# One chunk less of look-ahead for a gated state-space block, with new helper orders, an unrolled scan and another tail

## The chip, the cores and the metric

One core of a Trainium2 chip. The metric is the device time of one execution in microseconds (us), median of several runs.

## What is computed

The input x is 8 sequences of 512 steps with 256 features; everything is float32.

```python
xr, gate = jnp.split(x @ W_in.T, 2, axis=-1)
xr = xr + t_emb[:, None, :]
xc = jax.lax.conv_general_dilated(...) + b_conv
...
xc = jax.nn.silu(xc)
xn = (xc - mu) / jnp.sqrt(var + 1e-05) * ln_g + ln_b
Bm, Cm, dt = jnp.split(xn @ W_xproj.T, 3, axis=-1)
dt = jnp.tanh(dt @ W_dt.T + b_dt) * 0.01
Ad = 1.0 + dt * (-jnp.tanh(A_log))
Bd = Bm * jnp.minimum(jnp.linalg.norm(xn, axis=-1, keepdims=True), 1.0)
h = jnp.clip(h * ad[:, :, None] + bd[:, :, None] * xt[:, None, :], -10.0, 10.0)
yt = jnp.einsum('bd,bdh->bh', ct, h)
y = ys + D * xn
x = x + y * jax.nn.silu(gate) @ W_out.T
```

The inner width is 512 channels, the state has 16 rows per sequence. The line with `h` is a recurrence over the 512 steps.

## The kernel before, in words

Time is cut into 32 chunks of 16 steps. A chunk has 8 sequences times 16 steps = 128 rows, so every matrix of a chunk fills the 128 partitions. The state h of all 8 sequences times 16 state rows is one 128x512 tile; a ring of 8 such tiles holds the last 8 steps.

**VectorE (DVE)** runs the recurrence and little else. A step is four instructions: `scan_pre` (pre = h*ad + v) for each half of 256 channels, then `scan_clip` for each half. After step 2 of a chunk `gated` multiplies the finished y of the chunk before by the gate (`yg`). Chunks 0 to 3 and 28 to 31 stand in the program one after the other; chunks 4 to 27 are a hardware loop (`Fori`) of 12 rounds of two chunks.

The term v of a step comes from two sources. For steps 0 to 3 it lies in the PSUM banks pv0 to pv3, made by `step_products` on TensorE. For steps 4 to 15 (12 a chunk) the normalized rows xn are stored to DRAM (`store_scratch`), come back spread over 128 partitions (`load_xv`, 12 loads of 256 KB) and are scaled in place by ScalarE (`scale_v`, 12 times a chunk).

**TensorE (PE)** does for each chunk `project` (input projection), `conv` with four taps (n = 0 to 3), `turn_xhat` and `turn_back` (transposes), `token_coef` and `row_coef` (B, C and dt), `step_products`, `skip` and four `y_group` (r = 0 to 3, each of which reads four finished steps of h), `gate`, `turn_y` and `project_out`. `y_group(r)` waits for step 4r+3 of the scan, and frees four slots of the ring of h.

**ScalarE (ACT)** evacuates PSUM and does all activations: `window`, `conv_silu`, `row_mean`, `row_variance`, `normal`, `xn_by_channel`, `square`, `xn_by_token`, `spread_tokens` (8 instructions), `row_coef_out`, `round_weights`, `gate_silu`, `y_by_channel`, `output`, and the 12 `scale_v`. **GpSimd (POOL)** takes small roots (`norm_root`, `cap_root`), makes the decay `ad` (`decay`) and, with `spread_rows`, the weights `cw` of `y_group`. **SyncE (SP)** issues all DMAs.

Each engine's order is written out by hand: `window` (PE), `steps` (ACT), `roots` (POOL) and `pair` (SP) say what is done beside chunk c of the scan. Before the change a chunk passes through four stages: beside scan chunk c, PE projects chunk c+4, convolves c+3, turns c+2 (up to xn) and finishes the coefficients and products of c+1. So xn of chunk c+2 is stored beside chunk c, and its loads come one chunk later. Before the first chunk and beside it another order, written out singly, fills this pipeline (`conv(0, 1, ...)`, `project(0, 2)` and so on). The semaphores are named by what they tell of: s_xn (xn made), s_v (step scaled), s_v0 (products in PSUM), s_zx, s_blk, s_bc, s_cw (coefficients), s_yg (y_group done).

Of the kernel before, what the change touches and what calls it, by code (L numbers as in the profile page):

```python
# [25 lines left out]
DI, NS = 512, 16  # L26
# [35 lines left out]
def build(nc, d):  # L62
    with ExitStack() as ctx:
# [68 lines left out]
        bc = [sb(f"bc{j}", [128, 2, T]) for j in range(2)]  # L132
# [18 lines left out]
        Z, BLK, OUT = slice(0, 48), 64, slice(0, 256)  # L151
# [83 lines left out]
        def _(sp):  # L235
# [74 lines left out]
            load_xt(0, 3)  # L310
            store_scratch(0, 0)
            load_xv(0, 0)
            store_scratch(0, 1)
# [12 lines left out]
        def _(pe):  # L326
            def project(i, k):
# [4 lines left out]
                if from_chunk(i, k, 4):  # L332
                    pe.wait_ge(s_sg, num(i, k, 1, -3))
# [56 lines left out]
            def step_products(i, k, waits_xn=True):  # L390
# [4 lines left out]
                if waits_xn:  # L395
                    pe.wait_ge(s_xn, num(i, k, 1, 2))
# [10 lines left out]
            def skip(i, k):  # L407

                if from_chunk(i, k, 2):
                    pe.wait_ge(s_ygs, num(i, k, 1, -1))  # L410
                elif from_chunk(i, k, 1):
                    pe.wait_ge(s_xn, 3)
# [27 lines left out]
            def turn_y(i, k, last=False):  # L440
                pe.wait_ge(s_ygs, num(i, k, 1, 1))
                if not last:
                    pe.wait_ge(s_pre[1], num(i, k, T, T + 3))
# [4 lines left out]
            def project_out(i, k, last=False):  # L448
                pe.wait_ge(s_yts, num(i, k, 1, 1))
                if from_chunk(i, k, 1):  # L450
                    pe.wait_ge(s_fin, num(i, k))
                if not last:
                    pe.wait_ge(s_pre[1], num(i, k, T, T + 4))
                for kt in range(KT):
                    pe.matmul(pv[3][:, OUT][:, 128 * kt:128 * kt + 128], xtb[k % 2][:, kt, :], ident[:, :],  # L455
                              start=(kt == 0), stop=False)
                for m in range(MT):
                    mm = pe.matmul(pv[3][:, OUT], ygT[:, m, :], wout[:, m, :], start=False, stop=(m == MT - 1))  # L458
                mm.then_inc(s_o, 1)

            def window(i, k, c):
                if c >= 1:
                    y_group(i, k - 1, 3)
                if c + 2 < NCH:
                    turn_xhat(i, k + 2, pv[0])
                if c + 1 < NCH:
                    token_coef(i, k + 1)
                skip(i, k)
                if c + 3 < NCH:
                    conv(i, k + 3, 0)  # L470
# [5 lines left out]
                if c + 2 < NCH:  # L476
                    turn_back(i, k + 2, pv[0])
                if c + 3 < NCH:
                    conv(i, k + 3, 1)
                if c >= 1:  # L480
                    project_out(i, k - 1)
                y_group(i, k, 1)
                if c + 3 < NCH:
                    conv(i, k + 3, 2)
                    conv(i, k + 3, 3)
                gate(i, k, min(4, NCH - c))
                y_group(i, k, 2)
                if c + 1 < NCH:
                    step_products(i, k + 1, c + 2 < NCH)
                if c + 4 < NCH:  # L490
                    project(i, k + 4)
# [29 lines left out]
            step_products(0, 0, False)  # L521
# [3 lines left out]
            project(0, 2)  # L525
            turn_xhat(0, 1, py[1])
            conv(0, 2, 0)
            turn_back(0, 1, py[1])
            token_coef(0, 1)
            conv(0, 2, 1)  # L530
            pe.wait_ge(s_dd, 1)
            skip(0, 0)
            y_group(0, 0, 0)
            row_coef(0, 1)
            conv(0, 2, 2)
            conv(0, 2, 3)
            step_products(0, 1, False)
            project(0, 3)
            y_group(0, 0, 1)
            turn_xhat(0, 2, py[1])  # L540
            pe.wait_ge(s_later, LATER)
            gate(0, 0, 4)
            turn_back(0, 2, py[1])
            y_group(0, 0, 2)
            for n in range(TAPS):
                conv(0, 3, n)
            project(0, 4)
# [111 lines left out]
        def _(act):  # L659
# [74 lines left out]
            def row_coef_out(i, k):  # L734
# [3 lines left out]
                if from_chunk(i, k, 2):  # L738
                    act.wait_ge(s_cw, num(i, k, 1, -1))
                    act.wait_ge(s_v, num(i, k, COPIED, -COPIED))  # L740
                act.activation(th[:, :], pv[1][:, BLK + 2 * T:BLK + 3 * T], ACT.Tanh, bias=bdt).then_inc(s_th, 1)  # L741
                act.activation(bc[k % 2][:, :, :].rearrange("p n t -> p (n t)"), pv[1][:, BLK:BLK + 2 * T], ACT.Copy  # L742
                               ).then_inc(s_bc, 1)
# [9 lines left out]
            def scale_v(i, k, s):  # L753
# [5 lines left out]
                act.activation(xv[j][:, n, :], xv[j][:, n, :], ACT.Copy, scale=bc[j][:, 0, s:s + 1]).then_inc(s_v, 1)  # L759
# [19 lines left out]
            def steps(i, k, c):  # L779
                if c + 2 < NCH:  # L780
                    normal(i, k + 2)
                if c + 3 < NCH:
                    window(i, k + 3)
                if c >= 1:
                    scale_v(i, k, 5)
                if c + 1 < NCH:
                    spread_tokens(i, k + 1)
                if c >= 1:
                    scale_v(i, k, 6)
                if c + 2 < NCH:  # L790
                    xn_by_channel(i, k + 2, pv[0])
                if c >= 1:
                    scale_v(i, k, 7)
                    y_by_channel(i, k - 1)
                scale_v(i, k, 8)
                if c + 1 < NCH:
                    row_coef_out(i, k + 1)
                    round_weights(i, k + 1)
                if c + 2 < NCH:
                    square(i, k + 2, pv[0])  # L800
                scale_v(i, k, 9)
                scale_v(i, k, 10)
                if c + 2 < NCH:
                    xn_by_token(i, k + 2, pv[0])
                scale_v(i, k, 11)
                if c >= 1:
                    output(i, k - 1)
                scale_v(i, k, 12)
                scale_v(i, k, 13)
                if c + 3 < NCH:  # L810
                    conv_silu(i, k + 3)
                    row_mean(i, k + 3)
                    row_variance(i, k + 3)
                scale_v(i, k, 14)
                scale_v(i, k, 15)
                gate_silu(i, k)
                if c + 1 < NCH:
                    scale_v(i, k + 1, 4)

# [4 lines left out]
            act.wait_ge(s_zero, 1)  # L824
# [47 lines left out]
            xn_by_channel(0, 2, py[1])
            scale_v(0, 0, 14)
            scale_v(0, 0, 15)
            square(0, 2, py[1])
            gate_silu(0, 0)
            scale_v(0, 1, 4)
            xn_by_token(0, 2, py[1])
            conv_silu(0, 3)
            row_mean(0, 3)  # L880
            row_variance(0, 3)
# [6 lines left out]
            y_by_channel(15, 1)  # L888
# [4 lines left out]
        def _(pool):  # L893
# [31 lines left out]
            def spread_rows(i, k):  # L925

                pool.wait_ge(s_bc, num(i, k, 1, 1))
                if from_chunk(i, k, 2):
                    pool.wait_ge(s_yg, num(i, k, 4, -4))
                pool.tensor_tensor(cw[k % 2][:, :, 0:128].rearrange("p r (q n) -> p r q n", q=4)[:, :, :, 0:NB],  # L930
                                   bcast(bc[k % 2][:, 1, :].rearrange("p (r q) -> p r q", r=4), 3, NB),
# [97 lines left out]
```

## Time and profile before

| | us |
|---|---|
| median of 3 runs (lowest, highest) | 697.72 (696.37, 698.58) |
| the profiled execution, its own time | 698.05 |
| span of its trace | 696.2 |
| DVE busy | 655.2 (94%) |
| PE busy | 642.3 (92%) |
| ACT busy | 542.7 (78%) |
| POOL busy | 119.3 (17%) |
| DMA: bytes, mean rate | 123.93 MB, 178 GB/s |

Busy times are sums over instructions of one engine; the span is from the first to the last instruction. Rows of a timeline give start, duration of the merged group (the next one may begin before it ends, so paces are read from start to start), engine, line, operation, tiles and count, and in brackets the idle time before it and who ended it.

### The profile page before, as it was taken

What the parts mean: (1) busy time and instruction counts of PE and PEld (TensorE: products, weight loads), DVE (VectorE), ACT (ScalarE), POOL (GpSimd) and SP (SyncE); (2) the same over time, 40 slices, a digit from 0 to 9 for tenths busy, and PEclk for the clock granted to TensorE, in tenths of its full rate; (3) what the DMA queues carried; (4) which work ended last, traced back from release to release, by engine and by line L of the source; (5) the groups of instructions that cost most, each with busy time, mean ns of one, the idle gap of its engine ahead of it and who ended that gap; (6) DMA issues with size and microseconds to landing.
All of it is one profiled execution on the core that took longest, in us unless ns stands there. A gap on an engine that the chain in (4) does not pass through costs nothing.

```text
span 696.2 us, 17194 instructions
## 1 busy us (share of the span) xinstructions
PE 642.3 (92%) x4465; PEld 424.0 (61%) x4465; DVE 655.2 (94%) x2113; ACT 542.7 (78%) x1345; POOL 119.3 (17%) x229
## 2 busy tenths in 40 slices
PE   8799999999999999999999999999999999987965
PEld 6667666666665666666566666656666665643532
DVE  5557999999999999999999999999999999999993
ACT  4577888987878798787879878787988878887550
POOL 0112133111111121111112111111211111132100
PEclk9989999999999999999999999999999999999795
DMA  5489986767787666778867677786667778667500
GB/s 142 138 215 231 232 211 172 208 169 185 188 211 198 176 183 173 181 188 211 205 169 185 172 180 191 208 207 175 182 167 183 193 203 218 166 163 179 144 8 8
DMA packets 75051, 123.93 MB, mean 178 GB/s; under 512 B 8544, under 2 KB 21112, under 8 KB 75016
## 3 DMA queue, kind: packets, MB, share of 16 engines
q1 hardware_dynamic: 75024, 123.62, 69.0%
q8 instruction: 11, 0.18, 0.1%
q14 instruction: 16, 0.13, 0.1%
HBM read 110.97 MB, written 12.58 MB: 177 GB/s over the span
## 4 chain that ended last, share of the span: by engine, by line
DVE 66%; issue 22%; PE 2%; ACT 2%; DVEq 0%; POOL 0%; ACTq 0%; POOLq 0%
DVE pre L571 43%; DVE h L579 22%; DVE yg L587 1%; PE pv L458 1%; ACT xv L759 1%; PE py L425 0%; PE pv L455 0%; ACT zx L730 0%; ACT xnT L711 0%; PE pv L445 0%; PE pv L380 0%; ACT xh L704 0%; DVEq L651 0%; ACT ygT L771 0%; PE pv L363 0%
## 5 line engine op out<-in xcount | busy, mean ns | idle before, releaser
L571 DVE SCALAR_TENSOR_TENSOR pre<-h,ad,xv 128x256 f32<-128x256 f32 x768 | 338.1, 480 | 11.1 <-ACT xv L759 10.9
L759 ACT ACTIVATE xv<-xv,bc 128x512 f32<-128x512 f32 x384 | 272.9, 747 | 0.0
L579 DVE TENSOR_SCALAR h<-pre 128x256 f32<-128x256 f32 x1024 | 254.7, 290 | 0.1
L425 PE MATMUL py<-h,cw 128*32 128x512 f32 x1024 | 138.2, 612 | 23.7 <-DVE h L579 23.6
L347 PEld LDWEIGHTS pc<-diag,xr 128*128 128x128 f32 x1024 | 122.6, 193 | 26.7 <-issue 25.1
L347 PE MATMUL pc<-diag,xr 128*128 128x128 f32 x1024 | 134.1, 280 | 1.4 <-ACT xr L670 1.2
L571 DVE SCALAR_TENSOR_TENSOR pre<-h,ad,pv 128x256 f32<-128x256 f32 x256 | 110.8, 473 | 5.7 <-issue 3.2
L730 ACT ACTIVATE zx<-pv,cols 128x48 f32<-128x48 f32 x248 | 52.5, 364 | 62.8 <-PE pv L380 62.8
L923 POOL TENSOR_SCALAR ad<-th,acol 128x16 f32<-128x16 f32 x32 | 18.6, 581 | 348.0 <-ACT th L741 338.7
L336 PEld LDWEIGHTS pg<-xt,win 128*128 128x128 f32 x512 | 59.7, 191 | 23.2 <-issue 22.5
L336 PE MATMUL pg<-xt,win 128*128 128x128 f32 x512 | 65.3, 281 | 0.5 <-ACT sg L765 0.5
L425 PEld LDWEIGHTS py<-h,cw 128*32 128x32 f32 x1024 | 20.4, 108 | 73.6 <-DVE h L579 60.4
L458 PE MATMUL pv<-wout,ygT 128*128 128x256 f32 x256 | 64.4, 397 | 0.0
L437 PE MATMUL pg<-win,xtb 128*128 128x512 f32 x128 | 60.6, 594 | 0.4 <-ACT xr L670 0.4
L458 PEld LDWEIGHTS pv<-wout,ygT 128*128 128x128 f32 x256 | 49.0, 202 | 5.9
L380 PE MATMUL pv<-wx,xnT 128*128 128x48 f32 x256 | 35.9, 285 | 12.4 <-DVE pre L571 12.4
L711 ACT ACTIVATE xnT<-pv,cols 128x128 f32<-128x128 f32 x118 | 45.9, 515 | 0.8 <-PE py L363 0.8
L380 PEld LDWEIGHTS pv<-wx,xnT 128*128 128x128 f32 x256 | 32.4, 199 | 19.7 <-DVE pre L571 15.9
L386 PEld LDWEIGHTS pv<-cols,zx 128*128 128x128 f32 x192 | 24.4, 195 | 26.8 <-issue 26.8
L667 ACT ACTIVATE xr<-pg 128x512 f32<-128x512 f32 x32 | 19.1, 596 | 25.5 <-PE pg L336 25.5
L414 PE MATMUL py<-ddiag,xnT 128*128 128x128 f32 x256 | 37.3, 291 | 0.0
L403 PE MATMUL pv<-xn,w 32*128 32x512 f32 x256 | 36.5, 639 | 0.5 <-ACT bc L742 0.5
(81 smaller groups left out, 658.0 us busy)
## 6 DMA issues: line engine op xcount, KB each, us to landing
xv<-xn_scratch SPq DMA_DIRECT2D x384, 256.0 KB, 4.8
xn_scratch<-xn SPq DMA_DIRECT2D x32, 256.0 KB, 2.1
xt<-in_xT SPq DMA_DIRECT2D x32, 128.0 KB, 2.1
xtb<-in_xT SPq DMA_DIRECT2D x32, 128.0 KB, 2.1
out<-fin SPq DMA_DIRECT2D x32, 128.0 KB, 1.7
win<-in_w_in SPq DMA_DIRECT2D x2, 512.0 KB, 5.1
wout<-in_w_out SPq DMA_DIRECT2D x1, 512.0 KB, 6.5
rows<-in_rows SPq DMA_DIRECT2D x1, 100.0 KB
```

Of the source, the lines that this page charges most:

```text
L336: mm = pe.matmul(pg[:, 128 * m:128 * m + 128], win[:, kt, 128 * m:128 * m + 128], xt[k % 2][:, kt, :], start=(m == 0 and kt == 0), stop=(m ...
L347: pe.matmul(pc[:, 128 * m:128 * m + 128], xr[k % 2][:, m, 32 * n:32 * n + 128], diag[:, n, m, :], start=(n == 0 and m == 0), stop=False)
L380: mm = pe.matmul(pv[1][:, Z], xnT[k % 2][:, m, :], wx[:, m, :], start=(m == 0), stop=(m == MT - 1))
L414: mm = pe.matmul(py[k % 2][:, 128 * m:128 * m + 128], xnT[k % 2][:, m, :], ddiag[:, m, :], start=(m == 0), stop=False)
L425: mm = pe.matmul(py[k % 2][32 * q:32 * q + 32, :], c_of[:, 128 * r + 32 * q:128 * r + 32 * q + 32], h[:, (4 * r + q) % 8, :], start=False, ...
L437: mm = pe.matmul(pg[:, :], xtb[k % 2][:, kt, :], win[:, kt, DI:], start=(kt == 0), stop=(kt == KT - 1))
L458: mm = pe.matmul(pv[3][:, OUT], ygT[:, m, :], wout[:, m, :], start=False, stop=(m == MT - 1))
L571: dve.scalar_tensor_tensor(out=pre[:, half], in0=h[:, (s - 1) % 8, half], scalar=ad[k % 2][:, s:s + 1], in1=v[:, half], op0=ALU.mult, op1= ...
L579: dve.tensor_scalar(h[:, s % 8, half], pre[:, half], -CLIP, CLIP, ALU.max, ALU.min).then_inc(s_h[e], 1)
L711: made = act.activation(xnT[k % 2][:, m, :], bank[:, 128 * m:128 * m + 128], ACT.Identity, scale=gain[:, m:m + 1], bias=beta[:, m:m + 1])
L730: made = act.activation(zx[:, :, :, b], pv[1][:, Z].rearrange("p (n s) -> p n s", n=3), ACT.Copy, scale=rowmask[:, b:b + 1])
L759: act.activation(xv[j][:, n, :], xv[j][:, n, :], ACT.Copy, scale=bc[j][:, 0, s:s + 1]).then_inc(s_v, 1)
```

## The change

- **Look-ahead.** Beside scan chunk c, PE now projects c+3, convolves c+2, and does all of turning, coefficients and products for c+1. SP stores xn of chunk c+1 and loads it back at once.
- **cw.** `spread_rows` on POOL is gone. TensorE transposes the C coefficients (one transpose in place of one of three `row_coef` matmuls) and ACT copies them out of PSUM into `cw`.
- **Orders** of PE, ACT, POOL and SP beside a chunk, and of the first chunk, are new.
- **Scan.** DVE's loop is written out: all 32 chunks stand in the program.
- **Tail.** The last `gated`, `turn_y` and the copy to ygT go in halves of 256 channels; `residual` stands ahead of the last y_group; `filler` matmuls, whose result nobody reads, stand beside the last chunk (2) and before its last y_group (3).

```diff
@@ SP pair @@
-                    if c + 4 < NCH:
-                        load_xt(i, k + 4)
+                    if c + 3 < NCH:
+                        load_xt(i, k + 3)
                     if c + 1 < NCH:
+                        store_scratch(i, k + 1)
                         load_xv(i, k + 1)
                         load_back(i, k + 1)
-                    if c + 2 < NCH:
-                        store_scratch(i, k + 2)
...
@@ PE @@
             def row_coef(i, k):
                 pe.wait_ge(s_zx, num(i, k, 1, 1))
-                for n in range(3):
-                    mm = pe.matmul(pv[1][:, BLK + T * n:BLK + T * n + T], zx[:, n, :, :].rearrange("p s b -> p (s b)"),
-                                   tsel, start=True, stop=True)
+                for n, kind in enumerate((0, 2)):
+                    pe.matmul(pv[1][:, BLK + T * n:BLK + T * n + T], zx[:, kind, :, :].rearrange("p s b -> p (s b)"),
+                              tsel, start=True, stop=True)
+                mm = pe.transpose(pv[1][:, TURNED], zx[:, 1, :, :].rearrange("p s b -> p (s b)"), ident[:, :])
                 mm.then_inc(s_blk, 1)
...
+            def filler(bank, n):
+
+                for j in range(n):
+                    pe.matmul(bank[:, :], diag[:, 0, 0, :], win[:, 0, 0:DI], start=True, stop=True)
...
+            residual(15, 1)
+            filler(pc, 3)
             y_group(15, 1, 3)
-            turn_y(15, 1, last=True)
-            project_out(15, 1, last=True)
+            for e in range(2):
+                last_turn(15, 1, e)
+            for e in range(2):
+                last_out(15, 1, e)
@@ DVE @@
-            pair(0, 0)
-            pair(1, 1)
-            with dve.Fori(MAIN.start, MAIN.stop) as i:
-                pair(i)
-            pair(14, 14)
-            pair(15, 15)
-            gated(15, 1)
+            for i in range(NCH // 2):
+                pair(i, i)
...
+            for e in range(2):
+                half = slice(256 * e, 256 * e + 256)
+                dve.tensor_tensor(yg[:, half], py[1][:, half], sg[:, half], ALU.mult).then_inc(s_ygs, 1)
@@ ACT row_coef_out @@
-                act.activation(bc[k % 2][:, :, :].rearrange("p n t -> p (n t)"), pv[1][:, BLK:BLK + 2 * T], ACT.Copy
-                               ).then_inc(s_bc, 1)
+                act.activation(bc[k % 2][:, :], pv[1][:, BLK:BLK + T], ACT.Copy).then_inc(s_bc, 1)
+                if from_chunk(i, k, 2):
+                    act.wait_ge(s_yg, num(i, k, 4, -4))
+                act.activation(cw[k % 2][:, :, 0:128].rearrange("p r (q n) -> p r q n", q=4)[:, :, :, 0:NB],
+                               pv[1][:, TURNED].rearrange("p (q r n) -> p r q n", q=4, r=4), ACT.Copy).then_inc(s_cw, 1)
@@ POOL roots @@
                 if c + 1 < NCH:
+                    cap_root(i, k + 1)
                     decay(i, k + 1)
                 if c + 2 < NCH:
-                    cap_root(i, k + 2)
-                if c + 1 < NCH:
-                    spread_rows(i, k + 1)
-                if c + 3 < NCH:
-                    norm_root(i, k + 3)
+                    norm_root(i, k + 2)
```

**PE, from the last y_group of a chunk to the first of the next**, before the loop; in the names 0 and 1 are the chunk's parity. Before:

```order
L425 MATMUL py0<-h,cw0 32x512 x4
L363 MATMUL pv0<-ident,xh 128x128 x4
L380 MATMUL pv1<-wx,xnT0 128x48 x4
L414 MATMUL py1<-ddiag,xnT1 128x128 x4
L347 MATMUL pc<-diag,xr0 128x128 x4
L445 MATMUL pv2<-ident,yg 128x128 x4
L425 MATMUL py1<-h,cw1 32x512 x4
```

Now:

```order
L420 MATMUL py0<-h,cw0 32x512 x4
L360 MATMUL pv0<-ident,xh 128x128 x4
L409 MATMUL py1<-ddiag,xnT1 128x128 x4
L344 MATMUL pc<-diag,xr1 128x128 x4
L439 MATMUL pv2<-ident,yg 128x128 x4
L369 MATMUL pv0<-ident,xnT0 128x128 x4
L377 MATMUL pv1<-wx,xnT0 128x48 x4
L344 MATMUL pc<-diag,xr1 128x128 x4
L420 MATMUL py1<-h,cw1 32x512 x4
```

`turn_y` (on yg) now stands ahead of `turn_back` and `token_coef` of the next chunk, and both of these ahead of the first y_group.

**ACT, from conv_silu (xc) to the gate (sg)**, in the loop. Before:

```order
L678 ACTIVATE xc,msum<-pc 128x512
L684 ACTIVATE nmu<-msum 128x1
L690 ACTIVATE sqv,vsum<-xc,nmu 128x512
L759 ACTIVATE xv1<-xv1,bc1 128x512 x2
L765 ACTIVATE sg<-pg 128x512
```

Now:

```order
L695 ACTIVATE xc,msum<-pc 128x512
L778 ACTIVATE xv1<-xv1,bc1 128x512
L701 ACTIVATE nmu<-msum 128x1
L756 REGISTER_ALU
L757 ACTIVATE th<-pv1,cols 128x16
L758 ACTIVATE bc0<-pv1 128x16
L760 REGISTER_ALU
L761 ACTIVATE cw0<-pv1 128x4x4x8
L707 ACTIVATE sqv,vsum<-xc,nmu 128x512
L769 ACTIVATE w0<-zx,cols 128x128
L778 ACTIVATE xv1<-xv1,bc1 128x512
L784 ACTIVATE sg<-pg 128x512
```

The coefficients of the next chunk (th, bc, cw, w0) now leave PSUM here, near the chunk's end; before they left it in the first half.

**SP, between two bursts of loads**, in the loop. Before:

```order
L271 DMA xtb1<-in_xT 128x256
L248 ISA
L248 DMA xn_scratch<-xn0 128x512
L277 ISA
L277 DMA out_0<-fin1 128x256
L241 ISA
L241 DMA xt1<-in_xT 128x256
L50 ISA
L262 ISA
L262 DMA xv0<-xn_scratch 128x1x512
```

Now:

```order
L271 DMA xtb1<-in_xT 128x256
L277 ISA
L277 DMA out_0<-fin1 128x256
L241 ISA
L241 DMA xt0<-in_xT 128x256
L248 ISA
L248 DMA xn_scratch<-xn0 128x512
L50 ISA
L262 ISA
L262 DMA xv0<-xn_scratch 128x1x512
```

The rows look alike, but the stored chunk is another: before, the store was of the chunk after the one whose loads follow; now the loads follow their own store.

## Rows read from the trace of the kernel before

**Rows 1.** Busy time per engine, and the chain that ended last, by engine
```profile
PE 642.3 (92%) x4465; PEld 424.0 (61%) x4465; DVE 655.2 (94%) x2113; ACT 542.7 (78%) x1345; POOL 119.3 (17%) x229
DVE 66%; issue 22%; PE 2%; ACT 2%; DVEq 0%; POOL 0%; ACTq 0%; POOLq 0%
```

**Rows 2.** Timeline of DVE: first steps of loop chunks, gated, first steps of written-out chunks
```profile
300.44 0.87 DVE L571 SCALAR_TENSOR_TENSOR pre<-h,ad,pv 128x256 f32<-128x256 f32 x2
...
304.01 0.68 DVE L587 TENSOR_TENSOR yg<-py,sg 128x512 f32<-128x512 f32 x1
...
320.88 0.87 DVE L571 SCALAR_TENSOR_TENSOR pre<-h,ad,pv 128x256 f32<-128x256 f32 x2 [0.29 <-issue]
...
340.98 0.87 DVE L571 SCALAR_TENSOR_TENSOR pre<-h,ad,pv 128x256 f32<-128x256 f32 x2
...
644.12 0.87 DVE L571 SCALAR_TENSOR_TENSOR pre<-h,ad,pv 128x256 f32<-128x256 f32 x2
...
664.00 0.87 DVE L571 SCALAR_TENSOR_TENSOR pre<-h,ad,pv 128x256 f32<-128x256 f32 x2
```

**Rows 3.** Timelines of DVE and POOL: step 10 of chunks 29 and 31; spread_rows
```profile
636.77 1.03 DVE L571 SCALAR_TENSOR_TENSOR pre<-h,ad,xv 128x256 f32<-128x256 f32 x2
...
676.53 0.87 DVE L571 SCALAR_TENSOR_TENSOR pre<-h,ad,xv 128x256 f32<-128x256 f32 x2
...
636.04 1.08 POOL L930 TENSOR_TENSOR cw<-bc,cols 128x128 f32<-128x128 f32 x1
...
311.52 0.48 POOL L930 TENSOR_TENSOR cw<-bc,cols 128x128 f32<-128x128 f32 x1
```

**Rows 4.** Timeline of PE in one loop chunk: its two waits, and the next chunk's
```profile
300.56 1.07 PE L425 MATMUL py<-h,cw 128*32 128x512 f32 x8 [0.38 <-DVE h L579]
...
302.55 1.09 PE L380 MATMUL pv<-wx,xnT 128*128 128x48 f32 x8 [0.34 <-DVE pre L571]
...
320.65 1.06 PE L425 MATMUL py<-h,cw 128*32 128x512 f32 x8 [0.37 <-DVE h L579]
```

**Rows 5.** Waits between 298 and 340 us (two chunks); ACT's timeline around xn
```profile
ACT zx L730 <- PE pv L380: 4.1, 2, 2.3
...
ACT xr L667 <- PE pg L336: 1.9, 2, 1.0
...
309.94 1.43 ACT L759 ACTIVATE xv<-xv,bc 128x512 f32<-128x512 f32 x2
311.58 0.69 ACT L721 ACTIVATE xn<-pv,ncap 128x512 f32<-128x512 f32 x1 [0.21 <-POOL ncap L915]
```

**Rows 6.** Store to landing; landing of chunk 0's first load, then its last
```profile
xn_scratch<-xn SPq DMA_DIRECT2D x32, 256.0 KB, 2.1
...
DMA to landing us min/median/max: 3.5/3.5/3.5
...
DMA to landing us min/median/max: 7.7/7.7/7.7
```

**Rows 7.** Starts of chunks 0, 1, 2 on DVE; PE's wait; window 32:40 (PE, PEld, DVE, ACT, POOL, PEclk, DMA)
```profile
25.18 0.87 DVE L571 SCALAR_TENSOR_TENSOR pre<-h,ad,pv 128x256 f32<-128x256 f32 x2 [2.47 <-PE pv L403]
...
54.05 0.87 DVE L571 SCALAR_TENSOR_TENSOR pre<-h,ad,pv 128x256 f32<-128x256 f32 x2
...
78.05 0.87 DVE L571 SCALAR_TENSOR_TENSOR pre<-h,ad,pv 128x256 f32<-128x256 f32 x2
...
31.01 0.66 PE L363 MATMUL py<-ident,xh 128*128 128x128 f32 x4 [2.91 <-ACT xh L704]
...
32.00:40.00 8.00, 7.19 (x42) 6.36 (x40) 4.75 (x17) 6.52 (x20) 0.79 (x2) 0.57 0.99 239
```

**Rows 8.** The chain of waits after the last step: start, us, what
```profile
683.84 1.98 PE py L425 x8
...
685.84 0.70 DVE yg L587
...
689.61 3.43 PE pv L458 x8
```

More of the change, by code:

```diff
@@ L131, in build @@
         th = sb("th", [128, T])
-        bc = [sb(f"bc{j}", [128, 2, T]) for j in range(2)]
+        bc = [sb(f"bc{j}", [128, T]) for j in range(2)]
         ad = [sb(f"ad{j}", [128, T]) for j in range(2)]
@@ L438, in gate, with turn_y @@
                 mm.then_inc(s_gate, 1)
-            def turn_y(i, k, last=False):
+            def turn_y(i, k):
                 pe.wait_ge(s_ygs, num(i, k, 1, 1))
-                if not last:
-                    pe.wait_ge(s_pre[1], num(i, k, T, T + 3))
+                pe.wait_ge(s_pre[1], num(i, k, T, T + 3))
                 for m in range(MT):
@@ L459, in project_out, with last_turn, last_out @@
                 mm.then_inc(s_o, 1)
+            def filler(bank, n):
+                for j in range(n):
+                    pe.matmul(bank[:, :], diag[:, 0, 0, :], win[:, 0, 0:DI], start=True, stop=True)
+            def last_turn(i, k, e):
+                pe.wait_ge(s_ygs, num(i, k, 1, e + 1))
+                for m in range(2 * e, 2 * e + 2):
+                    mm = pe.transpose(pv[2 - 2 * e][:, 128 * m:128 * m + 128], yg[:, 128 * m:128 * m + 128], ident[:, :])
+                mm.then_inc(s_yt, 1)
+            def last_out(i, k, e):
+                pe.wait_ge(s_yts, num(i, k, 1, e + 1))
+                for m in range(2 * e, 2 * e + 2):
+                    mm = pe.matmul(pv[3][:, OUT], ygT[:, m, :], wout[:, m, :], start=False, stop=(m == MT - 1))
+                if e == 1:
+                    mm.then_inc(s_o, 1)
             def window(i, k, c):
@@ L463, in window @@
                     y_group(i, k - 1, 3)
+                if c + 1 < NCH:
+                    turn_xhat(i, k + 1, pv[0])
+                skip(i, k)
                 if c + 2 < NCH:
[L465 to L470 removed]
+                    conv(i, k + 2, 0)
                 if c >= 1:
                     turn_y(i, k - 1)
[L473 removed]
+                if c + 1 < NCH:
+                    turn_back(i, k + 1, pv[0])
+                    token_coef(i, k + 1)
+                if c + 2 < NCH:
+                    conv(i, k + 2, 1)
+                y_group(i, k, 0)
+                if c + 2 < NCH:
+                    conv(i, k + 2, 2)
+                if c >= 1:
+                    project_out(i, k - 1)
+                if c + 2 < NCH:
+                    conv(i, k + 2, 3)
                 if c + 1 < NCH:
                     row_coef(i, k + 1)
[L476 to L481, printed above, removed]
                 y_group(i, k, 1)
[L483 to L486, printed above, removed]
+                gate(i, k, min(3, NCH - c))
+                if c == NCH - 1:
+                    filler(pc, 2)
                 y_group(i, k, 2)
                 if c + 1 < NCH:
[L489 to L491 removed]
+                    step_products(i, k + 1)
+                if c + 3 < NCH:
+                    project(i, k + 3)
             def pair(i, fixed=None):
@@ L520, in _ @@
             row_coef(0, 0)
-            step_products(0, 0, False)
             pe.wait_ge(s_parts, 96)
@@ L524, in _ @@
             conv(0, 1, 3)
[L525 to L530, printed above, removed]
+            step_products(0, 0)
             pe.wait_ge(s_dd, 1)
             skip(0, 0)
+            project(0, 2)
+            turn_xhat(0, 1, pv[0])
             y_group(0, 0, 0)
+            turn_back(0, 1, pv[0])
+            token_coef(0, 1)
+            for n in range(TAPS):
+                conv(0, 2, n)
             row_coef(0, 1)
-            conv(0, 2, 2)
-            conv(0, 2, 3)
-            step_products(0, 1, False)
-            project(0, 3)
[L539 to L547, printed above, removed]
+            y_group(0, 0, 1)
+            y_group(0, 0, 2)
+            pe.wait_ge(s_later, LATER)
+            gate(0, 0, 3)
+            step_products(0, 1)
+            project(0, 3)
             window(0, 1, 1)
@@ L818, in steps @@
                     scale_v(i, k + 1, 4)
+                if c + 2 < NCH:
+                    normal(i, k + 2)
             def pair(i, fixed=None):
@@ L887, in _ @@
             pair(15, 15)
-            y_by_channel(15, 1)
+            act.wait_ge(s_o, NCH - 1)
+            for e in range(2):
+                act.wait_ge(s_yt, NCH + e)
+                act.activation(ygT[:, 2 * e:2 * e + 2, :].rearrange("p m n -> p (m n)"),
+                               pv[2 - 2 * e][:, 256 * e:256 * e + 256], ACT.Copy).then_inc(s_yts, 1)
             output(15, 1)
@@ L954, in _ @@
             decay(0, 0)
-            pool.wait_ge(s_zero, 3)
-            spread_rows(0, 0)
             norm_root(0, 1)
-            cap_root(0, 1)
-            decay(0, 1)
-            spread_rows(0, 1)
-            norm_root(0, 2)
-            cap_root(0, 2)
-            norm_root(0, 3)
+            roots(0, 0, 0)
             roots(0, 1, 1)
```

139 lines of the change are left out of this document (61 added, 78 removed).

## The prediction
> **What bounds the kernel now.** I read the busy times first: DVE 94%, PE 92% [rows 1]; the chain that ended last runs over DVE, with PE and ACT at 2% each. Then DVE's timeline [rows 2]. The reader should see one pace there: steps follow each other without idle time. A pair of loop chunks takes 340.98 - 300.44 = 40.54 us, 20.27 a chunk, and the back edge of the loop is one idle of 0.29. A written-out chunk takes 664.00 - 644.12 = 19.88. Same instructions, same tiles, so the loop's registers and branch cost 0.39 a chunk. Next [rows 3]: step 10 of chunk 29 takes 1.03 for a pair that takes 0.87 in chunk 31; over the first lies `spread_rows` on POOL (636.04, 1.08 long), beside the second nothing. In the chunks of both kinds the long step sits where `spread_rows` runs. I put 0.16 a chunk on it.
>
> Then the helpers, because they are nearly full too. PE comes round in 320.65 - 300.56 = 20.09, with waits of 0.37 and 0.34 [rows 4]; its work is 19.4 a chunk by the waits shown, and about 19.2 if read from start to start. ACT waits 4.1 + 1.9 in two chunks, and 0.5 in smaller ones (40.54 - 6.5 = 34.0), so it works 17.0 a chunk [rows 2, 5]. The head: chunk 0 lasts 54.05 - 25.18 = 28.9 and chunk 1 24.0, against 19.9 [rows 7]. The tail: from 683.84 to the end of the span, 696.2, is 12.4, of which PE's projection is 3.43 [rows 8].
>
> **The change, part by part.**
>
> *Written-out scan.* 24 chunks go from 20.27 to 19.88: 9.4 us off, all of it on the path [rows 2].
>
> *No spread_rows.* 29 chunks (2 to 30) lose 0.16 each: 4.6 off [rows 3]. The bounds are 0 (if something else lengthens that step) and 0.24, the excess of the loop's long step. In its place ACT gets one strided copy of 128 columns (0.3 taken; a whole `xn` of 512 is 0.69 [rows 5], so 0.15 to 0.7) and PE swaps a matmul pair for a transpose, about 0.1 less. ACT is then at 17.3, PE at 19.1 to 19.3, both still under 19.72.
>
> Here a rule speaks against a small figure. POOL's `spread_rows` and the scan overlap for 1.08, yet DVE loses only 0.16; the same instruction takes 0.48 in the loop, where DVE has gaps between instructions [rows 3]. The Trainium skill, page "SBUF — State Buffer", section "Who interferes with whom", says that a DVE and a GpSimd instruction that need the shared port pair exclude each other for a whole instruction. By it removal would free 0.48 to 1.08 a chunk, 15 to 33 us; the trace agrees that they disturb each other, but not on that size for DVE, so the sum keeps 0.16. What I do take from the rows is that POOL is slower beside a gapless scan, about twice. Six small POOL instructions a chunk remain, and `normal` now waits for three of them: some 0.6 us later than a loop chunk of before would suggest. ACT has 2.4 a chunk to cover that.
>
> *The shorter look-ahead.* Zero is taken off and added, if every helper stays inside 19.72. I walked one chunk from its start T. `gated` ends at T + 4.2 (304.01 + 0.68 - 300.44) [rows 2]; PE's y_group, turn_xhat, skip and conv(0) are done at about T + 3.5, so PE's spare time gathers as one wait of 0.4 to 0.6 ahead of `turn_y`. After it comes unbroken work until the next `turn_y`, 19.1 to 19.3 later. `step_products` of the next chunk ends at about T + 18.0, 1.7 before DVE wants it. ACT made xn at T + 11.1 before (311.58 - 300.44) [rows 2, 5]; the new order has one scale_v more ahead of it, and `normal` and the coefficient copies less, so xn is done at about T + 11.1 again, but now it is that of chunk c+1. Its store is issued 0.3 later, takes 2.1, and the first load lands 3.5 after that [rows 6]: T + 17.0, just as ACT comes to scale_v(k+1, 4). The later loads have more room: the last lands 7.7 after its issue in the busiest burst [rows 6], near T + 29, and is scaled at T + 35.
>
> So the closed round is: xn, 5.9 to the landing, then 11.3 of ACT's work (17.3 less what lies between xn and that scale) until the next xn. That is 17.2, and 2.5 of cover in 19.72. If the cover is gone, ACT is late, then xnT, then PE's `turn_back`, and last DVE's step 0.
>
> *Head.* The first `step_products` moves behind conv(0, 1, 3): DVE starts 0.4 later, 25.6. Chunk 0 has no `gated`: 16 steps are 19.1. ACT no longer carries the preparation of chunks 2 and 3 beside chunk 0; walking its new list, scale_v 4 is done 0.35 after DVE wants it, steps 6 and 15 lose 0.2 together, and the others are in time. PE had an idle time of 2.91 at 28 to 31, and in the stretch 32 to 40 the granted clock was 0.57, mostly the lower level of 1.2 GHz [rows 7]. The new order idles as long there, in three pieces. With the same clock, four convs and a y_group come late for step 12: 1.65. With the full clock: nothing. I take the low clock, since the row before shows it. Chunk 1 starts at 25.6 + 19.1 + 0.55 + 1.65 = 46.9 (45.2 to 49), and since its v is stored at about 39.3 and landed by 46, chunk 1 takes 19.7. Chunk 2 starts at 66.6 in place of 78.05: 11.4 off.
>
> *Tail.* y_group, half-size gated, transposes, copy and projections overlap. At full clock the end of the projection comes 3.9 after the last step and at the low clock some 6.7, against 693.04 - 683.84 = 9.2 [rows 8]; fin and the last store (3.2) stay. That is 5 or 2.5 off; the fillers keep PE busy ahead of it, so I take 4. Should they run at the low clock they end after the last step and give back up to 2.
>
> *Sum.* 9.4 + 4.6 + 11.4 + 4 = 29.4 off the profiled execution's own 698.05 (span 696.2 and 1.85 around it): 668.6. The median of the runs lies 0.3 lower: **668**.
>
> **Rivals.**
>
> *B, a helper sets the pace.* PE has only 0.4 to 0.6 a chunk. If one more wait that was covered appears, for example step_products for `w0` (ACT's round_weights ends at T + 15.9, PE wants it at 16.9), PE goes round in 20.0 and DVE waits 0.3 a chunk. For it: PE's 92%, and the coefficient copies that now stand late on ACT. Against: each such wait has 0.9 or more. 668 + 30 x 0.3 = 677.
>
> *C, the loads come late: slower.* The cover of 2.5 is used up when store plus first load take over 8.4. From 9.4 on a chunk costs 1 us more and the kernel is no faster than before. Rows: the worst landing is 7.7, with 2.1 and 0.3 that is 10.1 [rows 6], a round of 21.4, 1.7 more for 30 chunks: 719. For it: today these loads are issued a whole chunk ahead, and the cover falls to a tenth. Against: 7.7 was the last of twelve queued loads, and the store now falls in a pause between bursts.
>
> *D, the long scan stalls on its own code.* 24 chunks more of instructions must be fetched. The four written-out chunks at the end show no idle time at all [rows 2], and four chunks in a row are an eighth of the new scan. If each of some 7 further fetches cost 0.8: 674. The Trainium skill, page "Runtime: NRT & Kernel Launch", section "Instruction fetch mechanics", holds sequential code to be mostly hidden and taken branches to be the risk, which is against D.
>
> *E, the change does not do what it says.* Another POOL instruction meets the scan in its place (cap_root and decay move) and the pace stays 19.88: 668 + 5 = 673.
>
> **How the numbers follow.** Forecast 0.62 (own range 663 to 672: full clock in head and tail, or neither), B 0.18, E 0.11, D 0.04, C 0.05. The range takes in B, D and E with some room: 661 to 682. Measurements of this kernel can tell 0.3% (2 us) from no change. Faster 0.95, same 0.01, slower 0.04; the last two are C.
>
> **What would show it.** Right: DVE's chunks from start to start 19.7 everywhere and no idle "issue"; no L930; chunk 2 starting near 66; PE's largest repeated wait ahead of `turn_y`, 0.4 to 0.6, released by DVE yg; ACT's scale_v(k+1, 4) with little or no wait for a DMA; y_group's last start near 658. B: a repeated DVE wait ahead of step 0 for PE pv, or ahead of step 12 for PE's y_group. C: ACT xv waiting for a DMA landing over 2 us each chunk. E: a 1.03 pair once a chunk. Wrong altogether if the chunks' pace is above 20.

## The result, and the profile after

The changed kernel takes 666.86 us (median of 4 runs, 666.28 to 667.13) against 697.42 (also 4 runs, 696.37 to 698.58): a ratio of 0.956, 95% interval 0.9543 to 0.9578. The forecast was 668, its range 661 to 682. The profiled execution takes 667.13 with a span of 665.4.

Busy times and the chain that ended last, from the profile's page of the changed kernel:

```profile
PE 626.5 (94%) x4443; PEld 419.9 (63%) x4443; DVE 643.6 (97%) x2114; ACT 544.9 (82%) x1378; POOL 126.0 (19%) x197
...
DVE 77%; issue 8%; PE 7%; ACT 4%; DMA 3%; SPq 0%; POOL 0%; ACTq 0%; DVEq 0%; POOLq 0%
```

DVE is busier by share and shorter in sum: 643.6 against 655.2 [rows 1]. With the loop back and `spread_rows` still away (e1, below) it is 647.7, so 4.1 of the 11.6 go with the loop, whose instructions are a little longer each, and 7.5 with `spread_rows`.

DVE's timeline of the changed kernel, the first steps of chunks 0, 1, 2 and of three chunks in the middle, and `gated`:

```profile
26.81 0.87 DVE L587 SCALAR_TENSOR_TENSOR pre<-h,ad,pv 128x256 f32<-128x256 f32 x2 [2.91 <-PE pv L400]
...
46.28 0.87 DVE L587 SCALAR_TENSOR_TENSOR pre<-h,ad,pv 128x256 f32<-128x256 f32 x2
...
66.00 0.87 DVE L587 SCALAR_TENSOR_TENSOR pre<-h,ad,pv 128x256 f32<-128x256 f32 x2
...
302.63 0.87 DVE L587 SCALAR_TENSOR_TENSOR pre<-h,ad,pv 128x256 f32<-128x256 f32 x2
...
306.20 0.68 DVE L603 TENSOR_TENSOR yg<-py,sg 128x512 f32<-128x512 f32 x1
...
322.50 0.87 DVE L587 SCALAR_TENSOR_TENSOR pre<-h,ad,pv 128x256 f32<-128x256 f32 x2
...
342.23 0.87 DVE L587 SCALAR_TENSOR_TENSOR pre<-h,ad,pv 128x256 f32<-128x256 f32 x2
```

No chunk after chunk 0 begins with an idle time. 342.23 - 322.50 = 19.73; of the 31 distances between chunk starts 28 are 19.71 to 19.73, two are 19.87 and 19.88 (322.50 - 302.63 is one), and the first, chunk 0 without `gated`, is 19.47. Chunk 2 starts 12.05 earlier than in [rows 7].

What the head lost before is in DVE's timeline of the kernel before, chunk 0: three of its waits for ACT's `scale_v`.

```profile
31.67 0.88 DVE L571 SCALAR_TENSOR_TENSOR pre<-h,ad,xv 128x256 f32<-128x256 f32 x2 [1.66 <-ACT xv L759]
...
38.70 0.88 DVE L571 SCALAR_TENSOR_TENSOR pre<-h,ad,xv 128x256 f32<-128x256 f32 x2 [3.13 <-ACT xv L759]
...
45.89 0.88 DVE L571 SCALAR_TENSOR_TENSOR pre<-h,ad,xv 128x256 f32<-128x256 f32 x2 [3.51 <-ACT xv L759]
```

From 25 to 78 us DVE waited 10.9 for `scale_v` and 1.8 for a y_group; in the changed kernel, from 26 to 66, it waits 0.3 for `scale_v`.

The helpers beside chunk 14 (T = 302.63), timelines of PE and ACT:

```profile
302.94 1.06 PE L420 MATMUL py<-h,cw 128*32 128x512 f32 x8
303.93 0.66 PE L360 MATMUL pv<-ident,xh 128*128 128x128 f32 x4
304.42 1.06 PE L409 MATMUL py<-ddiag,xnT 128*128 128x128 f32 x8
305.32 1.06 PE L344 MATMUL pc<-diag,xr 128*128 128x128 f32 x8
307.01 0.65 PE L439 MATMUL pv<-ident,yg 128*128 128x128 f32 x4 [0.64 <-DVE yg L603]
...
319.60 1.14 PE L400 MATMUL pv<-xn,w 32*128 32x512 f32 x8
```

```profile
313.20 0.74 ACT L738 ACTIVATE xn<-pv,ncap 128x512 f32<-128x512 f32 x1
...
320.03 0.72 ACT L778 ACTIVATE xv<-xv,bc 128x512 f32<-128x512 f32 x1 [0.73 <-DMA xv<-xn_scratch]
```

PE waits once a chunk, 0.64 for `gated`, in place of twice [rows 4]. `step_products` is over at 320.7, T + 18.0. ACT has xn at T + 11.3, and scales step 4 of the next chunk at T + 17.4, having waited 0.73 for its load (0.2 to 1.4 over the chunks). That wait is new: before, the load had landed a chunk earlier.

The chain of waits after the last step, of the changed kernel (y_group, half `gated`, transposes, copy, projection, fin):

```profile
658.03 1.11 PE py L420 x8
...
659.26 0.43 DVE yg L672
...
659.74 0.45 PE pv L467 x2
...
660.27 0.39 ACT ygT L906
...
660.71 2.01 PE pv L474 x8
...
662.74 0.38 ACT fin L796
```

From y_group's start to the end of the span it is 7.4, against 12.4 [rows 8]: PE pv is 2.01 for eight matmul passes where it was 3.43.

| term | forecast | measured (profiled executions) |
|---|---|---|
| chunks 2 to 31 (scan and spread_rows) | 14.0 | 605.8 - 592.0 = 13.8 |
| head, start of chunk 2 | 11.4 | 12.05 |
| tail | 4 | 5.0 |
| sum | 29.4 | 30.9 (698.05 - 667.13) |

### The profile page after: what moved, and what is told of

Same layout as the page of the kernel before. It is cut to its first block, busy times and chain, and to the rows that moved or that the text cites. A ratio compares the mean times of both kernels' runs of the same rounds, so it can differ in the third digit from the quotient of the medians.

```text
span 665.4 us, 16647 instructions
## 1 busy us (share of the span) xinstructions
PE 626.5 (94%) x4443; PEld 419.9 (63%) x4443; DVE 643.6 (97%) x2114; ACT 544.9 (82%) x1378; POOL 126.0 (19%) x197
## 4 chain that ended last, share of the span: by engine, by line
DVE 77%; issue 8%; PE 7%; ACT 4%; DMA 3%; SPq 0%; POOL 0%; ACTq 0%; DVEq 0%; POOLq 0%
DVE pre L587 50%; DVE h L595 25%; DVE yg L603 3%; ACT xv L778 2%; DMA xv<-xn_scratch 2%; PE pc L344 1%; DMA xn_scratch<-xn 1%; PE py L518 1%; PE pg L333 1%; PE py L420 1%; ACT zx L747 1%; ACT xn L738 0%; ACT xnT L728 0%; PE pv L369 0%; PE pv L474 0%
## 5 line engine op out<-in xcount | busy, mean ns | idle before, releaser
L595 DVE TENSOR_SCALAR h<-pre 128x256 f32<-128x256 f32 x1024 | 249.2, 285 | 0.0
L420 PE MATMUL py<-h,cw 128*32 128x512 f32 x1024 | 136.9, 607 | 11.3 <-DVE h L595 11.2
L344 PEld LDWEIGHTS pc<-diag,xr 128*128 128x128 f32 x1024 | 126.2, 192 | 27.6 <-issue 25.7
L344 PE MATMUL pc<-diag,xr 128*128 128x128 f32 x1024 | 139.5, 280 | 1.4 <-ACT xr L687 1.2
L942 POOL TENSOR_SCALAR ad<-th,acol 128x16 f32<-128x16 f32 x32 | 33.0, 1032 | 204.9 <-ACT th L757 166.2
L728 ACT ACTIVATE xnT<-pv,cols 128x128 f32<-128x128 f32 x126 | 47.5, 457 | 17.4 <-PE pv L360 16.6
L930 POOL TENSOR_SCALAR sscap<-ss 128x1 f32<-128x1 f32 x32 | 10.8, 338 | 267.7 <-ACT sqn L713 267.7
L455 PE MATMUL pv<-wout,ygT 128*128 128x256 f32 x248 | 58.7, 379 | 0.0
L432 PEld LDWEIGHTS pg<-win,xtb 128*128 128x128 f32 x128 | 21.7, 189 | 42.1 <-issue 42.1
L455 PEld LDWEIGHTS pv<-wout,ygT 128*128 128x128 f32 x248 | 44.8, 190 | 4.8
L713 ACT ACTIVATE sqn<-pv 128x512 f32<-128x512 f32 x32 | 19.1, 598 | 24.0 <-PE pv L369 24.0
L439 PE MATMUL pv<-ident,yg 128*128 128x128 f32 x124 | 20.1, 285 | 19.6 <-DVE yg L603 19.6
```

Of the source, the lines that this page charges most:

```text
L344: pe.matmul(pc[:, 128 * m:128 * m + 128], xr[k % 2][:, m, 32 * n:32 * n + 128], diag[:, n, m, :], start=(n == 0 and m == 0), stop=False)
L420: mm = pe.matmul(py[k % 2][32 * q:32 * q + 32, :], c_of[:, 128 * r + 32 * q:128 * r + 32 * q + 32], h[:, (4 * r + q) % 8, :], start=False, ...
L432: mm = pe.matmul(pg[:, :], xtb[k % 2][:, kt, :], win[:, kt, DI:], start=(kt == 0), stop=(kt == KT - 1))
L595: dve.tensor_scalar(h[:, s % 8, half], pre[:, half], -CLIP, CLIP, ALU.max, ALU.min).then_inc(s_h[e], 1)
L728: made = act.activation(xnT[k % 2][:, m, :], bank[:, 128 * m:128 * m + 128], ACT.Identity, scale=gain[:, m:m + 1], bias=beta[:, m:m + 1])
L942: pool.tensor_scalar(ad[k % 2][:, :], th[:, :], acol[:, 0:1], 1.0, ALU.mult, ALU.add).then_inc(s_ad, 1)
```

## The experiments

Ratios are to the kernel before, run on the same chip in the same turn (its medians: 698.07 for e1, e2, e3 and e9, 697.72 for e4 to e7, 696.60 for e8 and e10 to e12). "Over" is the difference of medians to the changed kernel's 666.86. The intervals of the ratios are 0.9 to 3.2 us to either side, so a difference of 1 or 2 us between medians shows nothing by itself; a stretch of a trace is what carries such a reading.

**e1, DVE's loop back in the changed kernel.**

```diff
-            for i in range(NCH // 2):
-                pair(i, i)
+            pair(0, 0)
+            pair(1, 1)
+            with dve.Fori(MAIN.start, MAIN.stop) as i:
+                pair(i)
+            pair(14, 14)
+            pair(15, 15)
```

> The changed kernel with one part undone: VectorE's chunks 4 to 27 are a hardware loop again. Theory (the written-out scan gives 0.39 us for each of 24 chunks, all on the path): 666.9 + 9.4 = 676, and DVE's chunk starts 19.95 and 20.3 apart in turn inside the loop, 19.72 outside it. Rival (the pace of 19.72 is set by PE or ACT, and DVE's gain is partly hidden): under 672, and the chunks in the loop stay near 19.9.

675.07 us (ratio 0.9677, 0.9654 to 0.9699), 8.2 over the changed kernel. Inside the loop the chunks are 19.86 and 20.21 apart in turn, 20.04 on average, outside 19.72: 0.31 a chunk, 7.6 in all. The theory holds, with a smaller figure: without `spread_rows` the loop costs 0.31, not 0.39. In the trace the loop adds 3.2 of idle time that waits for nothing shown (the back edge, 0.29 to 0.34 a round) and 4.1 of DVE's busy time. This run also showed that the head has two forms. Its chunk 0 lasted 21.02:

```profile
25.74 0.87 DVE L587 SCALAR_TENSOR_TENSOR pre<-h,ad,pv 128x256 f32<-128x256 f32 x2 [2.91 <-PE pv L400]
33.27 0.88 DVE L587 SCALAR_TENSOR_TENSOR pre<-h,ad,xv 128x256 f32<-128x256 f32 x2 [0.30 <-ACT xv L782]
42.74 0.49 DVE L595 TENSOR_SCALAR h<-pre 128x256 f32<-128x256 f32 x2 [1.42 <-PE py L420]
```

The last row is step 12's clip, waiting for a y_group. The window of 32 to 40 us, first of this kernel and then of the changed one (columns: PE, PEld, DVE, ACT, POOL, PEclk, DMA share, GB/s), tells why:

```profile
32.00:40.00 8.00, 7.39 (x38) 7.39 (x39) 7.70 (x26) 7.50 (x20) 1.71 (x2) 0.57 1.07 247
```

```profile
32.00:40.00 8.00, 7.23 (x66) 5.78 (x58) 7.75 (x27) 8.00 (x23) 1.72 (x2) 1.00 1.07 246
```

At a granted clock of 0.57, mostly 1.2 GHz, PE gets through 38 matmul passes in the time in which it gets through 66 at 1.00 (2.4 GHz). This part of the program is the same in both kernels; the clock differs from one execution to the next.

**e2, the written-out scan alone in the kernel before** (the same edit, the other way round).

> The kernel before with one part of the change alone: the scan written out. Theory: 24 x 0.39 = 9.4 us off, 697.4 - 9.4 = 688, chunks 19.88 apart with a long step once a chunk (spread_rows is still there). Rival (the old helper order cannot follow the faster scan): PE in the way, chunks near 20.1, 692 to 694.

688.92 us (ratio 0.9891, 0.9856 to 0.9926): 9.1 off, as the theory said, though not all of it is the scan. Chunks are 19.88 to 19.95 apart, but for three of 20.0 to 20.1. In the profiled execution (687.92, so 10.1 off) the stretch from chunk 2 to chunk 31 is 577.6 long where it was 586.0, 8.4 less; the other 1.8 lie in the head, where the granted clock from 32 to 40 us was 1.00 and had been 0.57. The old orders follow the faster scan.

**e3, spread_rows back on POOL in the changed kernel**: three `row_coef` matmuls, no `cw` copy on ACT, `step_products` does not wait for cw.

```diff
+                    spread_rows(i, k + 1)
...
-                act.activation(cw[k % 2][:, :, 0:128].rearrange("p r (q n) -> p r q n", q=4)[:, :, :, 0:NB],
-                               pv[1][:, TURNED].rearrange("p (q r n) -> p r q n", q=4, r=4), ACT.Copy).then_inc(s_cw, 1)
```

> The changed kernel with one part undone: cw is made by spread_rows on POOL again, row_coef is three matmuls, ACT copies no cw. Theory (spread_rows costs the scan 0.16 a chunk): 666.9 + 30 x 0.16 = 671.7, with one pair of scan instructions of 1.03 in each chunk. Rival (the port is held for the whole instruction): 0.5 to 1.1 a chunk, 682 to 700. Second rival (cw or the norm comes late on POOL): a wait of PE or ACT, and over 675.

673.51 us (ratio 0.9649, 0.9627 to 0.9672), 6.6 over. Chunks are 19.89 apart, 0.165 more than without, 5.1 for 31: the theory's figure, and far from a port held for a whole instruction. The long pair of scan instructions is back, over `spread_rows`, while the `decay` ahead of it lengthens nothing (timelines of DVE and POOL):

```profile
301.57 0.87 DVE L585 SCALAR_TENSOR_TENSOR pre<-h,ad,xv 128x256 f32<-128x256 f32 x2
...
302.77 1.04 DVE L585 SCALAR_TENSOR_TENSOR pre<-h,ad,xv 128x256 f32<-128x256 f32 x2
```

```profile
301.03 1.08 POOL L938 TENSOR_SCALAR ad<-th,acol 128x16 f32<-128x16 f32 x1 [6.51 <-ACT bc L757]
302.08 1.06 POOL L945 TENSOR_TENSOR cw<-bc,cols 128x128 f32<-128x128 f32 x1
```

The rest lies in chunk 0, which in this profiled execution had the lower clock (21.41 long, PEclk 0.61 in 32 to 40).

**e11, scan written out and cw by TensorE and ACT, in the kernel before**; look-ahead, orders, head and tail as before.

> The kernel before with two parts of the change: scan written out, and cw made by TensorE's transpose and ACT's copy; look-ahead, orders, head and tail stay as before. Theory (the chunk's pace comes from these two parts alone, the shorter look-ahead changes no steady chunk and is worth only the head): chunks 19.72 apart from chunk 2 on, chunk 2 starts near 76 to 78 as before, 688.9 - 5 = 684. Rival (the pace of 19.72 needs the new helper orders): chunks over 19.8, PE or ACT waited for by DVE, 686 to 690.

682.22 us (ratio 0.9789, 0.977 to 0.9809). Chunks 2 to 31 are 19.72 apart, the two exceptions at the same chunks as in the changed kernel. Chunk 2 starts at 77.87. So these two parts are the whole gain of the steady chunks, and the shorter look-ahead adds nothing there. The changed kernel, run beside it (e12), took 667.35, 14.9 less. Between the profiled executions it is 15.3: 77.87 - 66.23 = 11.6 in the head, 11.0 - 7.3 = 3.7 in the tail. No run has the shorter look-ahead without the new orders of the first chunk, so the 11.6 are what the two give together.

**e9, the tail as before in the changed kernel**: `gated(15, 1)`, `turn_y`, `y_by_channel` and `project_out` whole, no fillers.

> The changed kernel with the tail of before: gated, turn_y, ygT and project_out whole, residual behind y_group, no fillers. Theory (tail halves and fillers give 5.0 us together, 12.4 against 7.4): 671.9 with the clock low in the tail as before. Rival (most of it was the clock by chance): under 670, with the tail at the full clock without fillers.

671.14 us (ratio 0.9619, 0.9597 to 0.9641), 4.3 over, where 5.0 was expected and under 3.1 by the rival. The granted clock is 0.50 from 658 to 666, and the projection, whole and without fillers, takes 2.89.

**e4, the changed kernel without its five fillers.**

```diff
-                if c == NCH - 1:
-                    filler(pc, 2)
...
-            filler(pc, 3)
```

> The changed kernel without the five filler matmuls; the halves and the early residual stay. Theory (the fillers keep PE at the full clock in the tail): the granted clock falls to the lower level behind the last step and the tail grows by 1.5 to 2.5 us, 668.4 to 669.4. Rival (the clock would stay high anyway): same as the changed kernel, 666.9.

669.90 us (ratio 0.9599, 0.957 to 0.9628), 3.0 over. The halves in PE's chain after the last step, in this kernel:

```profile
662.89 3.79 PE pv L474 x8
...
666.69 0.02 issue
666.71 0.38 ACT fin L793
```

3.79 for the projection that takes 2.01 with fillers; the granted clock in 660 to 670 is 0.50 here, and 1.00 in 656 to 666 with them. The same holds over all profiles: the nine with fillers in the tail have this projection at 2.01, the five without (the kernel before, e2, e4, e9, e11) at 2.60 to 3.79. The tail from the last y_group is 10.2 in this execution, 2.9 more than with the fillers, and more than the 1.5 to 2.5 expected. Tails without halves and without fillers are 11.0 (e11) to 12.5 (e2), so the halves, with the early residual, are worth about 1 to 2 and the fillers 3. Part of this kernel's profiled time, 1.1, is again a slow chunk 0 (21.16).

**e5 and e6, loads ahead of the twelve**, into tiles nobody reads, to make the twelve land later; no output changes.

```diff
+                        for x in range(2):
+                            again = xs_dram[bass.ds(num(i, k), 1)].rearrange("o p n -> (o p) n")[8 * x:8 * x + NB, :]
+                            sp.dma_start(dum[x][:, :], bcast(again, 0, NS)).then_inc(s_dum, 16)
```

> The changed kernel with two more loads of 256 KB (into tiles nobody reads) ahead of the twelve of every chunk, so that the twelve land about 2.1 us later. Theory (the shorter look-ahead has 2.1 to 2.5 us of cover between landing and PE's turn_back): 666.9 to 669, ACT waits for the landing some 2.8 a chunk and no longer for PE's project. Rival (no cover is left, since ACT waits for a landing already): 2 us a chunk, 730.

> The same with four loads ahead, about 4.2 us later. Theory (cover of 2.1 to 2.5): 1.7 to 2.1 a chunk are not covered, 30 chunks, 718 to 730, slower than the kernel before. Rival (the cover is larger, or the DMA queue catches up): under 700.

With two: 672.55 us (ratio 0.9653, 0.9622 to 0.9684), 5.7 over, with every chunk from chunk 1 on still 19.72 long (but for the two exceptions); what is lost in the profiled execution, the fastest of the four (670.42, so 3.3 over), lies in chunk 0, 23.75 long. No trace shows where the slower three lost up to 4.3 more. The rival's 730 is refuted; the theory's 669 was too low, since it left out chunk 0. With four: 750.27 us (ratio 1.0742, 1.0696 to 1.0788), chunks 22.3 apart on average, DVE and PE waiting. ACT's waits in both, timelines from 300 us:

```profile
305.32 0.72 ACT L787 ACTIVATE xv<-xv,bc 128x512 f32<-128x512 f32 x1 [2.42 <-DMA xv<-xn_scratch]
...
311.52 0.60 ACT L722 ACTIVATE sqn<-pv 128x512 f32<-128x512 f32 x1 [0.26 <-PE pv L378]
```

```profile
301.06 0.72 ACT L787 ACTIVATE xv<-xv,bc 128x512 f32<-128x512 f32 x1 [4.90 <-DMA xv<-xn_scratch]
...
323.47 0.72 ACT L787 ACTIVATE xv<-xv,bc 128x512 f32<-128x512 f32 x1 [5.95 <-DMA xv<-xn_scratch]
```

With two loads ahead the wait for the load is 2.42 here (2.2 to 3.8 in the other steady chunks) and ACT's wait for PE ahead of `square` is down from 0.86 to 0.26, so nearly all the cover is used. With four the round is longer than the scan's chunk, which is rival C. It came out 2.6 a chunk slower, more than the 1.7 to 2.1 expected. The landings came later too: their medians, over stretches of 100 us, are 6.1 to 6.6 after the issue, against 5.3 to 5.6 with two. PE's granted clock also fell from time to time (0.948 over the span, 0.987 with two). How much of the excess either makes was not separated.

**e7 and e8, more work for PE** ahead of `gate`, in the bank that gate overwrites.

```diff
+                for x in range(2):
+                    pe.matmul(pg[:, 0:128], ident[:, :], win[:, 0, 0:128], start=True, stop=True)
```

(e8: one of 512 columns.)

> The changed kernel with two matmuls of 128 columns more in each chunk, ahead of gate, into a bank that gate overwrites (about 0.45 us a chunk). Theory (PE waits 0.64 a chunk for gated, so this much is free): 666.9 to 667.5, PE's wait ahead of turn_y falls to about 0.2. Rival (PE or ACT is the bound in truth): 0.45 x 30 = 13 more, 680.

> The changed kernel with one matmul of 512 columns more in each chunk ahead of gate, about 0.95 us of PE (two of 128 columns, 0.45, cost nothing). Theory (PE has 0.64 a chunk of cover): 0.3 a chunk is not covered, 29 to 31 chunks, 676, chunks 20.0 apart. Rival (more cover than the wait at turn_y shows): 667 to 670.

e7: 666.64 us (ratio 0.9558, 0.953 to 0.9587), nothing. e8: 668.06 (ratio 0.9579, 0.9561 to 0.9596) with chunks still 19.72 apart; its theory, 676, is refuted. Chunk 0 was 21.74 long in the profiled execution, at the lower clock and with one wait of DVE for `step_products`, 0.60, at its end. Its PE timeline has no wait left:

```profile
308.32 1.06 PE L344 MATMUL pc<-diag,xr 128*128 128x128 f32 x8
309.22 0.60 PE L441 MATMUL pv<-ident,yg 128*128 128x128 f32 x4
...
318.85 1.12 PE L432 MATMUL pg<-win,ident 128*128 128x512 f32 x2
319.81 1.88 PE L434 MATMUL pg<-win,xtb 128*128 128x512 f32 x4
```

PE's wait of 0.64 at turn_y in the changed kernel understates its cover. From start to start, conv's eight passes are 0.90, so PE was free at 306.22 and idle for 0.79 of 19.72. The added matmul takes 0.96 from start to start and makes the gate behind it 0.1 shorter, 0.86 in all, and that fills the idle time and no more: `turn_y` starts at T + 5.06 in chunk 1 and still in chunk 12, so PE's round has become that of the scan within 0.01.

**e10 and e12, fillers in the head, and the changed kernel again.**

```diff
             turn_xhat(0, 1, pv[0])
+            filler(py[1], 1)
             y_group(0, 0, 0)
+            filler(py[1], 1)
             turn_back(0, 1, pv[0])
...
             y_group(0, 0, 1)
+            filler(py[1], 1)
             y_group(0, 0, 2)
```

> The changed kernel with three filler matmuls of 512 columns in PE's idle times of chunk 0 (about 30.4, 32.8 and 40.5 us), into a bank that is free then. Theory (what PE idles in chunk 0 lets the granted clock fall in some executions, and chunk 0 is then 21.0 to 21.4 long in place of 19.5): the clock stays at the full level in 24 to 50, chunk 0 19.4 to 19.6 long, the spread of the runs smaller, median 0 to 1 us under the changed kernel's of the same call. Rival (the fillers delay y_group or turn_back, or the clock falls anyway): 0 to 2 us over it.

> The changed kernel itself, in the same call as the one with fillers in the head, as its comparison. 666.0 to 668.5; chunk 0 either near 19.5 (granted clock full in 32 to 40 us) or near 21.2 (clock there near 0.6).

With fillers 666.52 us (five runs, 666.27 to 666.80; ratio 0.9563, 0.9549 to 0.9576), without 667.35 (665.55 to 668.73; ratio 0.9574, 0.9554 to 0.9593). The medians cannot be told apart; the spread is 0.5 in place of 3.2. In the profile with fillers chunk 0 is 19.53 long and the granted clock 1.00 from 24 to 50, and its scan starts at 26.07, among the early starts (25.7 to 26.6) that in the other executions of the new head went with a chunk 0 of 21 or more. This fits the theory; one profile does not prove it. The profile beside it without fillers (e12) had the full clock too, with a chunk 0 of 19.72.

## Why the prediction was right, point by point

*What bounds the kernel.* Right. From chunk 2 on DVE's own pace is the bound, in the kernel before, in e2, in e11 and in the changed kernel: what was taken off DVE came off the time. PE runs without a wait in e8 and still does not slow it.

*Written-out scan and spread_rows.* The sum was right (14.0, measured 13.8). The split was off by a little: 0.39 and 0.16 were read from different kinds of chunk. e1 and e3 give 0.31 for the loop and 0.165 for `spread_rows` in a written-out scan; the 0.08 left is that `spread_rows` cost 0.24 inside the loop (20.27 against 20.04 in e1), the upper bound that was named. e3 speaks against a lock of a whole instruction on DVE: its price would have been 15 us or more. POOL's own instructions beside the gapless scan were slower only in part: the decay took 1.03 on average where it had been 0.58, and nothing waited for it.

*The look-ahead costs nothing.* Right, and within a few tenths at every point of the walk: `step_products` T + 18.0 as forecast, xn T + 11.3 (11.1), the scale of step 4 T + 17.4 (17.0), PE's one wait 0.64 (0.4 to 0.6). That xn came so near is in part luck: 311.58 is where `normal` starts in the kernel before and was read as its end, which is T + 11.8. The new order has xn half a microsecond earlier than the old one, and not at the same time. e5 and e6 bracket the cover of the loads: two loads ahead (2.1 us by the estimate) fit in, four (4.2) do not, where 2.5 was worked out. e8 shows PE's cover as about 0.8, not 0.4 to 0.6: the term read from the waits shown was too small, so rival B was less near than it looked.

*Head.* 12.05 measured, 11.4 forecast. The mechanism was right: DVE's 10.9 of waits for `scale_v` are down to 0.3. That the size came so near is in part luck: two parts of the term were off and nearly cancelled. The start of chunk 0 was taken as 25.6 and was 26.81, because the warm-up matmuls at the very start took 6.58 in that execution; in others (e1, e5, e6) they took 5.3 to 5.6 and the scan began at 25.7 to 25.8. And the 1.65 for the lower clock was not paid in that execution, while e1 paid 1.42 at the very step that was named (12). In e11, with the old depth and the old orders, chunk 2 starts at 77.87 even beside a faster scan; the shorter look-ahead and the new first chunk bought the head together, and which of them did how much was not tested.

*Tail.* 5.0 measured, 4 forecast between 2.5 and 5: with the fillers the clock stayed full (e4), so the upper end was the right one.

*Rivals.* B did not come (e7, e8). C did not come, but e6 shows that it is real and at most four loads away. D: no stall of the assumed size, 0.8, for which no row stood. Between 150 and 590 us queue 14, which carries instructions, moved 15 packets (0.12 MB) in the changed kernel and none in the kernel before, and all but two chunks stayed at 19.72. E did not come: the pace is 19.72, not 19.88.

## What to carry to other kernels

Where one engine does the recurrence back to back, its bound is the sum of its own start-to-start times: take the loop and the GpSimd work that lengthens its steps off it first, and compare written-out with looped pieces of the same trace to price both. A shorter look-ahead, with an order of the first chunk to match, was a gain in the head, and costs nothing beside full chunks as long as the closed round (store, load, scaling, preparation) stays under a chunk; measure that cover with loads or matmuls that do nothing. Ahead of a short serial tail, matmuls nobody reads can be worth more than splitting the tail (here 3 us against 1 to 2).

## What the runs showed of the hardware

- A small POOL instruction (`spread_rows`) beside a DVE scan costs DVE 0.165 a time in written-out code (e3, where it takes 1.06), and 0.24 in the loop (the kernel before against e1; it takes 0.48 there). The `decay` ahead of it in e3, 1.08 long, leaves the pair under it at 0.87.
- The same stretch of program ran at a granted clock of 1.00 in some executions and of 0.54 to 0.61 in others. In the new head the low level came in six executions whose warm-up matmuls had taken 5.3 to 6.2 (e1, e3, e4, e5, e6, e8; in e6 the stretch from 32 to 40 had 0.72), the full one in four where they had taken 6.4 to 6.6 (the changed kernel, e7, e9, e12), and in e10, where they had taken 5.5 and fillers stood in the gaps. PE's idle time of 1.42 ahead of the first y_group is the same in e1 and in the changed kernel, so it does not decide alone; what else does stays open.
- In all profiled kernels with a written-out scan but e6, whose chunks are uneven, the 15th and the 24th chunk are 0.15 longer, whatever the helpers do; with the loop they are not. The 0.15 lies ahead of step 4 in the one and of step 8 in the other each time, so something bound to the place in DVE's program does this. Fetching code is a candidate (the profile's page lists 30 packets on q14 against 16), but the packets do not point to it: in the changed kernel the two gaps end at 308.13 and 490.55, the nearest packets start after them, at 311.2 and 491.2, and the other packets between 150 and 590 us go with no gap. The cause stays open; it is 0.3 us in all.
